# A transformer layer on one core: expert and scatter steps planned later, gate values per block, ordered first transfers, and attention blocks taken from two head groups in turn

## The chip, the cores and the metric

The kernel runs on one NeuronCore of a Trainium2 chip. The metric is the device time of one execution in microseconds. The kernel before took 696.95 us, the median of three runs (694.43 to 697.33).

## What is computed

One layer for 2048 tokens of width 256: x + attention(LN(x)) + FFN(LN(x)). Cut to what matters:

```python
xn = layernorm(x)
q, k, v = rope(xn @ Wq + bq), rope(xn @ Wk + bk), xn @ Wv + bv     # 16 heads, 4 key/value heads, D = 16
p = softmax(where(causal, q @ k.T * D**-0.5, min), axis=-1)
attn = (p @ v) @ Wo
probs = softmax(xn @ gate_w.T);  top 2 of 8 experts, weights normalised
moe = sum over the two: weight * ((silu(xn @ w_gate) * (xn @ w_up)) @ w_down)          # I = 176
shared = ((silu(xn @ sw_gate) * (xn @ sw_up)) @ sw_down) * sigmoid(xn @ shared_gate_w) # IS = 704
out = x + attn + moe + shared
```

## The kernel before, in words

**Order.** `plan()` (line 146) is a small list scheduler in Python. It holds one stream per kind of step, each bound to one engine (`streams`, from line 159), the cost of a step (`COST`, line 136, and `length`), a lag per engine, the landing times of a few transfers (`LANDS`) and the needs of a step (`needs`). Again and again it takes the step with the smallest `order` and moves that engine's clock. The order is the start time, plus biases (`BIAS`, line 102): FFN matmuls are pushed back when they are ahead of attention by share of work (weight 8000 ns, `lead` 0.85), scores when they are ahead of the exponentials (weight 3000 ns, less 400 ns). Two candidates with the same order are decided by their place in the dictionary, since the comparison is strict:

```python
            if best is None or order < best[0]:
                best = (order, start + ns, kind, engine, step, False)
```

In the dictionary `scatter` and `low_e` stand ahead of `causal`, and `causal` ahead of `low`; `take_e` stands ahead of `exp`. `build()` then writes each engine's program in the order of `steps`, with semaphores between engines; every engine and every DMA queue works through its own program in order.

**Start.** SyncE loads x in four pieces, then weights and tables; ScalarE's queue loads four pieces of the shared FFN weights (line 831) at once. GpSimd clears `k_z` of group 0 (769), `q_st`, `cmat`, `k_z` of group 1 (772) and `v_all` (773). SyncE writes zeros from the cleared `k_z` into the buffer of routed tokens. VectorE takes statistics of block 0 (four tiles) and of the rest, and normalises block by block (981, 985). ScalarE rounds the shared weights and GpSimd subtracts (`split`, `split_low`, 781).

**Projections.** For each of four blocks of 512 tokens TensorE transposes and projects; ScalarE adds biases, VectorE rotates (`rope`, 1025 and 1031), and SyncE saves queries and keys to DRAM and, for group 0, straight into `q_st` and `k_z`. Routing on VectorE (`route`, five parts) follows the last block's logits, with a softmax on ScalarE, which also gives the tanh of the shared gate for all tokens (866). GpSimd then issues 32 indirect DMAs that scatter the tokens to expert order (`scatter`, 793).

**Expert weights.** For each of 8 experts in turn: SyncE loads the raw weights into one landing buffer (`raw_e`, 697), ScalarE rounds them (`take_e`, 862), GpSimd subtracts (`low_e`, 786, one instruction each), SyncE saves the pair (`save_e`, 701).

**Attention.** 16 blocks of one head group (four heads) and 512 queries. Scores (`score`, 1269, and the mask 1272) go into two PSUM banks and VectorE takes their maxima (`max`, 1097). When all of a block's maxima are there, their negatives join the queries in `qte` (ring of four blocks), scores are made again transposed (`escore`, 1289), ScalarE takes the exponential (`exp`, 874), GpSimd clears the square on the diagonal (`causal`, 801) and TensorE multiplies with the values (`values`, 1303). So scores of later blocks can run ahead of exponentials by up to four blocks. A block (g, qb) is group g, query block qb, and has 16 (qb + 1) units of score and of exponential. `BLOCKS` orders them by group; groups share two buffers, and group g is loaded (`load_group`, 717, 719) when the last block of group g - 2 is out.

**FFN.** 8 shared chunks of 256 tokens with 6 tiles each, then 23 routed chunks with 2 tiles each: gate and up (1337), tanh on ScalarE (892), two products on VectorE (1141, 1149), rounding on ScalarE (899), the low half on GpSimd (`low`, 807), and the second matmul (1355). A chunk's result leaves by ScalarE (`chunk_out`, 908 shared, 913 routed). The first shared one waits for routing part 2 (the gate values) and for the last rotation, and the next chunk's second matmul waits for it.

**End.** GpSimd fetches the routed results (817), VectorE mixes them in (1159), and for each query block whose four groups are done TensorE transposes and projects (`lift` 1366, `project` 1375), and the rows are added and stored.

Of the kernel before, what the change touches and what calls it, by code (L numbers as in the profile page):

```python
# [7 lines left out]
P = 128  # L8
T = 2048
HID = 256  # L10
# [32 lines left out]
LANDINGS = 4  # L43
Y_RING = 4
# [14 lines left out]
LAST_BLOCKS = [qb for g, qb in BLOCKS if g == KV_HEADS - 1]  # L59
# [41 lines left out]
LANDS = {"load_e": 6000.0, "save_e": 6000.0, "raw_e": 3000.0}  # L101
BIAS = {"ffn": 8000.0, "ffn_late": -400.0, "lead": 0.85, "score": 3000.0, "score_first": 400.0, "early": 0.0}
# [8 lines left out]
def length(step, mode=None):  # L111
# [19 lines left out]
    if mode is not None and (kind in TILED) != (mode == "tiled"):  # L131
# [4 lines left out]
COST = {"negate": 1200, "causal": 640, "turn_max": 240, "join": 560, "out": 490, "turn_out": 440, "divide": 700,  # L136
        "gate": 4 * 118, "up": 4 * 118, "tanh": 300, "silu": 330, "hidden": 330, "high": 300, "low": 730,
        "down": 3 * 118, "rest": 3 * 118, "chunk_out": 580, "stats": 3200, "root": 400, "norm": 2000, "xpose": 600,
        "store_xt": 700, "rope": 1050, "evac": 620, "xround": 1000, "vstore": 560, "logit": 320, "route": 2700,
        "softmax": 400, "rank": 250, "split": 900, "split_low": 2300, "take_e": 1100, "low_e": 3400, "raw_e": 500, "raw_s": 500,  # L140
        "save_e": 500, "ones": 1800, "load_group": 450 * 2 * GROUP, "scatter": 1300, "load_e": 1500, "load_x": 500,
        "turn_x": 230, "take_x": 500, "save_y": 450, "fetch": 1300, "mix": 340, "load_xe": 450, "lift": 500,
        "lifted": 900, "project": 460, "at": 480, "resid": 340, "final": 600, "store": 450}


def plan():
# [3 lines left out]
    for b, (_, qb) in enumerate(BLOCKS):  # L150
        for i in range(TPB * qb, TPB * (qb + 1)):
            maxima += [("score", b, i, kb, h) for kb in range(qb + 1) for h in range(GROUP)]
        for j in range(key_tiles(b)):
# [12 lines left out]
        "vstore": ("dve", [("vstore", b) for b in tokens]), "logit": ("dve", [("logit", b) for b in tokens]),  # L166
        "rope": ("dve", [("rope", b, n) for b in tokens for n in range(KINDS)]),
# [8 lines left out]
        "low_e": ("pool", [("low_e", e) for e in range(E)]), "save_e": ("sp", [("save_e", e) for e in range(E)]),  # L176
        "ones": ("sp", [("ones",)]),
# [28 lines left out]
                   "save", "route", "softmax", "rank", "split", "split_low", "ones", "load_group", "scatter")  # L206
# [3 lines left out]
    clock = {"pe": 0.0, "dve": 0.0, "act": 0.0, "pool": 6000.0, "sp": 0.0}  # L210
# [11 lines left out]
    def needs(kind, n, step):  # L222
# [20 lines left out]
        if kind == "logit":  # L243
            return [("proj", step[1], 2 * KINDS + 1)]
        if kind == "rope":
            return [("evac", step[1], 2 * step[2] + 1)] + of("save", n - STAGE)
# [9 lines left out]
        if kind == "scatter":  # L256
            return [("route", 4), ("low_e", E - 1)]
# [6 lines left out]
        if kind == "raw_e":  # L264
            return of("low_e", n - 1) + [("split_low", PIECES_GU + PIECES_DN - 1)]
        if kind == "take_e":
            return of("raw_e", n) + of("save_e", n - 2)
        if kind == "low_e":
            return of("take_e", n)
        if kind == "save_e":  # L270
            return of("low_e", n)
        if kind == "ones":
            return [("raw_e", E - 1)]
        if kind == "load_group":
            g = step[1]
            return [("ones",), *streams["save"][1]] if g == 1 else [("out", 4 * (g - 1) - 1)]
        if kind == "turn_max":
            return [("negate", step[1])] + of("out", step[1] - QTE_RING)
        if kind == "score":
            g, qb = BLOCKS[step[1]]  # L280
            ready = [("load_group", g)] if g else [("save", b, m) for b in range(qb + 1) for m in range(2)]
            return of("turn_max", step[1] - AHEAD) + ready
# [18 lines left out]
        if kind == "load_x":  # L301
            c = step[1]
            return [("scatter", NT - 1, TOP - 1)] + ([("turn_x", c - 2)] if c - 2 >= SHARED else [])
# [40 lines left out]
        if kind == "lift":  # L344
            mixed = [("mix", *FETCHES[TOP * TPB * (n + 1) - 1])]
            return [("divide", 12 + n)] + ([("project", n - 1, 1)] if n else []) + mixed
# [14 lines left out]
    while True:  # L361
        best = None
        for kind, (engine, queue) in streams.items():
# [10 lines left out]
            if kind == "split":  # L374
                ready = 9000.0 + 500 * n
# [14 lines left out]
            order = start + ns - length(step)  # L390
            if kind in ffn_kinds:
# [43 lines left out]
def build(nc, a, out):  # L435
# [16 lines left out]
    with ExitStack() as ctx:  # L452
# [111 lines left out]
        s_zero, s_vone = sem("s_zero"), sem("s_vone")  # L564
        s_fill, s_ones = sem("s_fill"), [sem(f"s_ones{n}") for n in range(HALF)]
# [74 lines left out]
        def _(sp):  # L640
# [16 lines left out]
            sp.wait_ge(s_zero, 1)  # L657
# [3 lines left out]

            sp.wait_ge(s_zero, 4)
            zeros = k_z[:, 1, :, :].rearrange("p h t -> p (h t)")
            per = SLOTS * HID // P
            flat_s = scr_s.rearrange("(p r) c -> p (r c)", p=P)
            for n in range(2):
# [795 lines left out]
```

## Time and profile before

| | us |
|---|---|
| median of three runs | 696.95 (694.43 to 697.33) |
| profiled execution, its own time | 698.64 |
| span of its trace | 696.9 |
| TensorE matmul busy | 598.0 (86%) |
| VectorE busy | 525.9 (75%) |
| ScalarE busy | 453.3 (65%) |
| GpSimd busy | 223.9 (32%) |
| chain that ended last | TensorE 61%, VectorE 20%, ScalarE 7% |
| mean granted TensorE clock | 0.938 of full |

Busy times of TensorE are those of single, overlapping matmuls, joined; a TensorE that is busy all the time need not be at its peak. A wait names what ended it last.

### The profile page before, as it was taken

The page shows a single profiled execution, that of the slowest core. Times are in us where ns is not written, and L with a number is a line of the kernel's source. Part 1 is how long each engine was busy: PE and PEld are TensorE (multiplying, and loading weights), DVE is VectorE, ACT ScalarE, POOL GpSimd, SP SyncE. Part 2 cuts the span into 40 slices and gives each one's busy share as a digit, 9 for nine tenths or more (in the row PEclk, how much of TensorE's full clock was granted, in tenths as well). Part 3 has the DMA queues.
Part 4 walks back from the last instruction along what each step waited for, and adds up shares of the span by engine and source line. Part 5 has one row for each costly group of instructions (what it writes and reads, how often), then busy time and mean ns, then how long its engine had stood idle before and what let it go on. Part 6 is the DMA issues. An engine that isn't in the chain of part 4 may idle for free.

```text
span 696.9 us, 11769 instructions
## 1 busy us (share of the span) xinstructions
PE 598.0 (86%) x3858; PEld 346.6 (50%) x3924; DVE 525.9 (75%) x1151; ACT 453.3 (65%) x966; POOL 223.9 (32%) x253
## 2 busy tenths in 40 slices
PE   0287759988999999999999999999999998988782
PEld 0273443441466666666665656655566553333331
DVE  6758878999678887888768787778777778997011
ACT  1365641640177868677787786777878677978881
POOL 8441333477321211311212123211212125762221
PEclk9999975995699999999999999999999999999885
DMA  9334765551100000010055543655533532322001
GB/s 320 155 98 118 252 213 170 161 196 51 53 1 3 1 0 2 8 32 8 14 178 188 175 149 120 169 175 182 186 106 110 169 103 71 105 68 62 22 24 60
DMA packets 33387, 74.53 MB, mean 107 GB/s; under 512 B 4896, under 2 KB 25120, under 8 KB 28976
## 3 DMA queue, kind: packets, MB, share of 16 engines
q1 hardware_dynamic: 29920, 65.79, 28.9%
q0 software_dynamic: 2560, 6.30, 3.0%
q10 hardware_dynamic: 848, 1.70, 0.7%
q8 instruction: 31, 0.51, 0.3%
q14 instruction: 28, 0.23, 0.1%
HBM read 48.74 MB, written 24.51 MB: 105 GB/s over the span
## 4 chain that ended last, share of the span: by engine, by line
PE 61%; DVE 20%; ACT 7%; issue 6%; DMA 2%; POOL 2%; SPq 1%; POOLq 0%; ACTq 0%; DVEq 0%
PE ps_m L1269 16%; PE ps_e L1289 15%; PE ps_gu L1337 11%; DVE mx L1097 10%; PE ps_d L1355 9%; PE ps_o L1303 4%; ACT prob L874 4%; PE ps_m L1272 2%; DMA x_t<-scr_y,place 1%; PE ps_m L1312 1%; DVE work L1141 1%; DVE x_in L985 1%; DVE y_all L1025 1%; DVE work L1149 1%; DVE mean_b L968 1%
## 5 line engine op out<-in xcount | busy, mean ns | idle before, releaser
L1097 DVE TENSOR_REDUCE mx<-ps_m 128x1 f32<-128x512 f32 (+3 forms) x640 | 364.8, 606 | 45.4 <-PE ps_m L1272 19.9
L874 ACT ACTIVATE prob<-ps_e 128x512 bf16<-128x512 f32 (+3 forms) x640 | 315.5, 536 | 94.6 <-PE ps_o L1303 63.0
L1269 PE MATMUL ps_m<-k_z,q_st 128*128 128x512 bf16 (+3 forms) x603 | 215.4, 372 | 24.5 <-DVE mx L1097 18.3
L1289 PE MATMUL ps_e<-qte,k_z 128*128 128x512 bf16 (+3 forms) x614 | 205.2, 357 | 14.9 <-ACT prob L874 11.1
L807 POOL TENSOR_TENSOR h_lo<-work,h_hi 128x256 fp32r<-128x256 f32 x94 | 68.3, 731 | 269.4 <-ACT h_hi L899 269.1
L1269 PEld LDWEIGHTS ps_m<-k_z,q_st 128*128 128x128 bf16 x640 | 61.1, 97 | 126.5 <-DVE mx L1097 107.6
L1289 PEld LDWEIGHTS ps_e<-qte,k_z 128*128 128x128 bf16 x640 | 60.7, 97 | 90.8 <-ACT prob L874 68.2
L1141 DVE SCALAR_TENSOR_TENSOR work<-work,ps_gu 128x256 f32<-128x256 f32 x94 | 39.1, 416 | 49.4 <-ACT work L892 48.9
L1337 PE MATMUL ps_gu<-x_r,ws_gu 128*128 128x256 f32 x384 | 71.2, 318 | 1.7 <-DVE work L1149 1.5
L801 POOL TENSOR_SCALAR_AFFINE_SELECT prob<-prob 128x512 bf16<-128x512 bf16 x64 | 41.1, 643 | 97.5 <-ACT prob L874 97.2
L892 ACT ACTIVATE work<-ps_gu 128x256 f32<-128x256 f32 x94 | 36.0, 384 | 48.9 <-PE ps_gu L1337 45.9
L1337 PEld LDWEIGHTS ps_gu<-x_r,ws_gu 128*128 128x128 f32 x384 | 57.0, 202 | 8.9 <-issue 6.1
L1303 PE MATMUL ps_o<-prob,v_all 128*32 128x512 bf16 (+3 forms) x640 | 53.6, 363 | 5.3 <-POOL prob L801 1.7
L1272 PE MATMUL ps_m<-mask_m,ident 128*128 128x128 bf16 x256 | 56.9, 228 | 0.4 <-DVE mx L1097 0.3
L899 ACT CAST h_hi<-work 128x256 fp32r<-128x256 f32 x94 | 38.0, 410 | 28.3 <-PE ps_d L1355 15.7
L1337 PE MATMUL ps_gu<-x_c,we 128*128 128x256 f32 x368 | 51.3, 290 | 0.2 <-DVE work L1149 0.2
L1337 PEld LDWEIGHTS ps_gu<-x_c,we 128*128 128x128 f32 x368 | 46.2, 189 | 2.3 <-issue 1.1
L1355 PE MATMUL ps_d<-ws_dn,h_hi 128*128 128x256 f32 x192 | 44.9, 322 | 0.5 <-POOL h_lo L807 0.4
L1355 PE MATMUL ps_d<-we,h_hi 128*128 128x256 f32 x184 | 44.2, 328 | 0.6 <-ACT land L913 0.6
L1149 DVE TENSOR_TENSOR work<-ps_gu,work 128x256 f32<-128x256 f32 x94 | 38.0, 418 | 1.7 <-POOL h_lo L807 0.8
L817 POOL DMA_INDIRECT x_t<-scr_y,place x32 | 31.4, 981 | 13.8 <-issue 7.5
L1355 PEld LDWEIGHTS ps_d<-ws_dn,h_hi 128*128 128x128 f32 x192 | 32.1, 195 | 5.5 <-issue 1.9
(132 smaller groups left out, 545.4 us busy)
## 6 DMA issues: line engine op xcount, KB each, us to landing
we<-scr_w SPq DMA_DIRECT2D x23, 1216.0 KB, 5.9
scr_w<-we SPq DMA_DIRECT2D x8, 1216.0 KB, 7.3
scr_y<-land SPq DMA_DIRECT2D x23, 256.0 KB, 6.1
land<-in_wex SPq DMA_DIRECT2D x8, 608.0 KB, 4.7
scr_s<-k_z SPq DMA_DIRECT2D x2, 1472.0 KB, 9.8
land<-scr_s SPq DMA_DIRECT2D x23, 128.0 KB, 2.1
x_in<-in_x SPq DMA_DIRECT2D x8, 256.0 KB, 3.9
out<-y_all SPq DMA_DIRECT2D x8, 256.0 KB, 2.1
```

Source lines behind the costliest of these rows:

```text
L801: nc.gpsimd.affine_select(out=square, in_=square, pattern=[[0, GROUP], [1, P]], compare_op=ALU.is_ge, fill=0.0, base=0, channel_multiplier ...
L807: nc.gpsimd.tensor_tensor(h_lo[:, n % F_RING, :], h_sb[:, n % 2, :], h_hi[:, n % F_RING, :].bitcast(F32), ALU.subtract).then_inc(lo_ok, 1)
L874: nc.scalar.activation(prob[:, n % P_RING, off:], ps_e[:, n % E_BANKS, off:], ACT.Exp, scale=SCALE).then_inc(e_exp, 1)
L1097: nc.vector.tensor_reduce(mx[:, i % TPB, h, kb:kb + 1], ps_m[:, slot % M_BANKS, 0:width(i, kb)], AX.X, ALU.max).then_inc(m_free, 1)
L1141: nc.vector.scalar_tensor_tensor(out=act_g[:, n % 2, :], in0=tanh[:, n % 2, :], scalar=1.0, in1=s_gu(gu_no[("gate", *step[1:])])[:, 0:SUB] ...
L1149: nc.vector.tensor_tensor(h_sb[:, n % 2, :], s_gu(gu_no[("gate", *step[1:])])[:, SUB:2 * SUB], act_g[:, n % 2, :], ALU.mult).then_inc(h_ok, 1)
L1269: mm = pe.matmul(bank, q_st[:, g % HALF, i * P:(i + 1) * P], k_z[:, g % HALF, h, kb * BLK:kb * BLK + w], start=True, stop=kb < qb)
L1272: mm = pe.matmul(bank[:, w - P:w], ident[:, :], mask_m[:, :], start=False, stop=True)
L1289: mm = pe.matmul(ps_e[:, n % E_BANKS, off:], k_z[:, BLOCKS[b][0] % HALF, h, j * P:(j + 1) * P], qte[:, b % QTE_RING, off:], start=True, st ...
L1303: mm = pe.matmul(ps_o[ROW * h:ROW * (h + 1), off:], v_all[:, j, BLOCKS[b][0], :], prob[:, nth[("exp", b, j, h)] % P_RING, off:], start=(j ...
L1337: mm = pe.matmul(ps_gu[:, slot, g, :], w_gate_up(c, which, k, g, t), x_of(c, k), start=(k == 0 and which == 0), stop=(k == KT - 1 and whic ...
L1355: mm = pe.matmul(ps_d[:, m, :], hp[:, n % F_RING, tokens], w_down(c, which, t), start=(t == 0 and m == 0 and i == 0), stop=(t == tiles_of( ...
```

## The change

The blocks are taken from two groups at a time, and the last uses of a group and the completion of a query block are worked out from that order. Expert loads are planned after all saves, the subtraction of an expert's weights is cut in four, scatters no longer wait in the plan for the expert weights, and these steps (`LATER`) get 700 ns added to their order. Biases and costs have new numbers; statistics, normalisation and rotation are planned as not overlapping GpSimd. ScalarE issues its weight loads only when x has landed; VectorE clears `k_z` of group 0, and GpSimd clears that of group 1 only after the last rotation. The shared gate is worked out per block of 512 tokens.

```diff
-BLOCKS = [(g, qb) for g, order in enumerate(((0, 1, 2, 3), (3, 1, 2, 0), (0, 2, 3, 1), (3, 2, 1, 0)))
-          for qb in order]
+BLOCKS = [(0, 0), (0, 1), (0, 2), (1, 0), (1, 1), (0, 3), (1, 3), (1, 2),
+          (2, 3), (2, 2), (3, 3), (3, 2), (2, 1), (3, 1), (2, 0), (3, 0)]
...
-BIAS = {"ffn": 8000.0, "ffn_late": -400.0, "lead": 0.85, "score": 3000.0, "score_first": 400.0, "early": 0.0}
+BIAS = {"later": 700, "shared": 0, "ffn": 2000, "ffn_late": 0, "lead": 0.75, "score": 1500, "score_first": 200, "early": 0}
...
+        "low_e": 2800 / E_PARTS + 60, "raw_e": 500, "raw_s": 1000, "save_e": 500, "zero": 3600, "fill": 1000, "ones": 1800,
+        "load_group": 480 * 2 * GROUP, "scatter": 980, "load_e": 1500, "load_x": 500, "turn_x": 225, "take_x": 500,
...
+LATER = ("low_e", "scatter", "take_e", "zero")
+SHARES_PORT = ("stats", "norm", "rope")
...
         if kind == "scatter":
-            return [("route", 4), ("low_e", E - 1)]
+            return [("route", 4), ("fill",)]
...
         if kind == "raw_e":
-            return of("low_e", n - 1) + [("split_low", PIECES_GU + PIECES_DN - 1)]
+            return of("low_e", E_PARTS * n - 1) + [("split_low", PIECES_GU + PIECES_DN - 1), ("save", NB - 1, KINDS - 1)]
...
-            return [("ones",), *streams["save"][1]] if g == 1 else [("out", 4 * (g - 1) - 1)]
+            return [("ones",), *streams["save"][1]] if g == 1 else [("out", LAST_OF[g - HALF])]
...
-            return [("rest", c, tiles_of(c) - 1), ("route", 2)] + ([("save_y", c - 2)] if c - 2 >= SHARED else [])
+            return [("rest", c, tiles_of(c) - 1), *([("gates", c // 2), ("rope", NB - 1, KINDS - 1)] if c < SHARED else [])] + ([("save_y", c - 2)] if c - 2 >= SHARED else [])
...
+            if kind in SHARES_PORT:
+                ready = max(ready, clock["pool"])
...
+            if kind in LATER:
+                order += BIAS["later"]
...
-            nc.gpsimd.memset(k_z[:, 0, :, :].rearrange("p h t -> p (h t)").bitcast(F32), 0.0).then_inc(s_zero, 1)
...
-            nc.gpsimd.memset(k_z[:, 1, :, :].rearrange("p h t -> p (h t)").bitcast(F32), 0.0).then_inc(s_zero, 1)
...
+                    cols = slice(n * E_ALL // E_PARTS, (n + 1) * E_ALL // E_PARTS)
+                    nc.gpsimd.tensor_tensor(we[e % 2][:, 1, cols], raw_e[:, cols], we[e % 2][:, 0, cols].bitcast(F32),
                                             ALU.subtract).then_inc(s_low_e, 1)
+                if step[0] == "zero":
+                    after(pool, s_rope, ("rope", NB - 1, KINDS - 1))
+                    nc.gpsimd.memset(k_z[:, 1, :, :].rearrange("p h t -> p (h t)").bitcast(F32), 0.0)\
+                        .then_inc(s_zero, 1)
...
+            act.wait_ge(s_x[NB - 1], 16)
             for n in range(LANDINGS):
...
+                if step[0] == "tanh_b":
+                    b = step[1]
+                    tiles = slice(TPB * b, TPB * (b + 1))
+                    after(act, s_logit, ("logit", b))
+                    nc.scalar.activation(gate[:, 0, tiles], lg[:, tiles, E], ACT.Tanh, scale=0.5).then_inc(s_tanh_b, 1)
...
-                    nc.scalar.activation(gate[:, 0, :], lg[:, :, E], ACT.Tanh, scale=0.5).then_inc(s_soft, 1)
...
                     if c < SHARED:
+                        after(act, s_gates, ("gates", c // 2))
                         if c == 0:
-                            after(act, s_route, ("route", 2))
                             after(act, s_rope, ("rope", NB - 1, KINDS - 1))
...
+            nc.vector.memset(k_z[:, 0, :, :].rearrange("p h t -> p (h t)").bitcast(F32), 0.0).then_inc(s_kz, 1)
...
+                    nc.vector.tensor_scalar(gate[:, 1, tiles], gate[:, 0, tiles], 1.0, 0.25, ALU.add,
+                                            ALU.mult).then_inc(s_gates, 1)
```

## Rows read from the trace of the kernel before

**Rows 1.** Windows: us busy of PE, PEld, DVE, ACT, POOL; clock, DMA, GB/s

```profile
98.00:123.00 25.00, 18.73 (x68) 8.43 (x69) 21.41 (x55) 3.11 (x5) 7.05 (x5) 0.59 0.65 211
151.60:184.20 32.60, 25.92 (x75) 5.92 (x75) 29.30 (x53) 0.38 (x1) 20.59 (x23) 0.58 0.20 64
200.00:550.00 350.00, 339.05 (x2379) 216.14 (x2422) 281.52 (x573) 266.55 (x593) 70.61 (x102) 1.00 0.31 98
579.00:640.00 61.00, 53.43 (x319) 20.42 (x326) 55.95 (x122) 51.28 (x98) 36.47 (x38) 1.00 0.30 87
640.00:682.20 42.20, 32.35 (x181) 13.12 (x182) 4.48 (x12) 34.18 (x76) 12.29 (x16) 0.84 0.08 26
```

**Rows 2.** Chain of waits from 200 to 550 us, shares by line

```profile
by line: PE ps_e L1289 22.3%; PE ps_m L1269 21.3%; PE ps_gu L1337 17.3%; PE ps_d L1355 14.1%; PE ps_o L1303 6.5%; DVE mx L1097 3.4%; issue 3.4%; ACT prob L874 2.9%; PE ps_m L1272 2.4%; PE ps_gu L1320 1.3%; PE ps_m L1312 1.1%; DVE work L1141
```

**Rows 3.** Timeline of GpSimd and ScalarE: first and last scatter of 32, what follows

```profile
134.82 1.14 POOL L793 DMA_INDIRECT scr_s<-x_in,place  x1 [0.17 <-issue]
...
174.14 0.96 POOL L793 DMA_INDIRECT scr_s<-x_in,place  x1 [0.31 <-issue]
175.11 1.23 POOL L801 TENSOR_SCALAR_AFFINE_SELECT prob<-prob 128x512 bf16<-128x512 bf16 x2
...
184.25 0.66 ACT L874 ACTIVATE prob<-ps_e 128x256 bf16<-128x256 f32 x2 [32.27 <-PE ps_o L1303]
```

**Rows 4.** Windows of the maxima alone, line 1097

```profile
98.00:123.00 25.00, 15.06 (x27) 0.59 0.65 211
...
151.60:184.20 32.60, 28.33 (x49) 0.58 0.20 64
...
200.00:550.00 350.00, 224.59 (x390) 1.00 0.31 98
```

**Rows 5.** Windows of the exponentials alone, line 874

```profile
640.00:682.20 42.20, 30.15 (x68) 0.84 0.08 26
```

**Rows 6.** Timeline of the start, VectorE and GpSimd

```profile
6.89 3.52 POOL L772 MEMSET k_z<- 128x4096 f32 x1
...
7.08 5.10 DVE L968 CAST mean_b<-mv 128x4 bf16<-128x4 f32 x1
...
10.35 1.81 POOL L773 MEMSET v_all<- 128x2048 bf16 x1
...
17.35 0.17 DVE L968 CAST mean_b<-mv 128x12 bf16<-128x12 f32 x1
...
18.91 4.05 DVE L985 TENSOR_SCALAR x_in<-x_in,rstd 128x256 bf16<-128x256 bf16 x4
18.93 3.56 POOL L781 TENSOR_TENSOR ws_gu<-land,ws_gu 128x768 fp32r<-128x768 f32 x2 [1.71 <-ACT ws_gu L856]
...
24.34 0.87 DVE L985 TENSOR_SCALAR x_in<-x_in,rstd 128x256 bf16<-128x256 bf16 x4
```

**Rows 7.** Timeline: the last rotation, the first shared output

```profile
80.36 0.42 DVE L1031 TENSOR_TENSOR o_all<-y_all 128x512 bf16<-128x512 bf16 x1
...
92.64 0.83 ACT L908 ACTIVATE y_all<-ps_d,gate 128x256 f32<-128x256 f32 x2
```

**Rows 8.** The expert casts: waits (us, times, longest) and their group of instructions

```profile
ACT we L862 <- DMA land<-in_wex: 9.3, 2, 7.5
...
L862 ACT CAST we<-land 128x1216 fp32r<-128x1216 f32 x8 | 9.6, 1202 | 9.3 <-DMA land<-in_wex 9.3
```

**Rows 9.** Windows of the maxima and of the exponentials, first 200 us

```profile
0.00:200.00 200.00, 82.33 (x147) 0.85 0.46 156
...
0.00:200.00 200.00, 22.92 (x50) 0.85 0.46 156
```

**Rows 10.** SyncE's timeline, and a DMA issue with its time to landing

```profile
294.35 0.37 SPq L738 DMA_DIRECT2D land<-scr_s  x1
...
298.90 0.33 SPq L717 DMA_DIRECT2D q_st<-scr_q  x1
...
k_z<-scr_k SPq DMA_DIRECT2D x12, 64.0 KB, 4.9
```

More of the change, by code:

```diff
@@ L133, in length @@
     return ns
[L136 to L143, printed above, removed]
+COST = {"negate": 1000, "causal": 645, "turn_max": 230, "join": 530, "out": 500, "turn_out": 440, "divide": 640,
+        "gate": 4 * 118, "up": 4 * 118, "tanh": 300, "silu": 330, "hidden": 332, "high": 300, "low": 730,
+        "down": 3 * 118, "rest": 3 * 118, "chunk_out": 560, "stats": 2400, "root": 250, "norm": 1800, "xpose": 620,
+        "store_xt": 690, "rope": 1150, "evac": 590, "xround": 1000, "vstore": 560, "logit": 400, "route": 2700,
+        "tanh_b": 200, "gates": 100, "softmax": 300, "rank": 250, "split": 800, "split_low": 1800, "take_e": 1150,
+        "low_e": 2800 / E_PARTS + 60, "raw_e": 500, "raw_s": 1000, "save_e": 500, "zero": 3600, "fill": 1000, "ones": 1800,
+        "load_group": 480 * 2 * GROUP, "scatter": 980, "load_e": 1500, "load_x": 500, "turn_x": 225, "take_x": 500,
+        "save_y": 500, "fetch": 1000, "mix": 400, "load_xe": 500, "lift": 480, "lifted": 900, "project": 450,
+        "at": 480, "resid": 400, "final": 650, "store": 500}
+LATER = ("low_e", "scatter", "take_e", "zero")
+SHARES_PORT = ("stats", "norm", "rope")
 def plan():
@@ L205, in plan @@
     early_kinds = ("stats", "root", "norm", "xpose", "store_xt", "proj", "evac", "xround", "vstore", "logit", "rope",
-                   "save", "route", "softmax", "rank", "split", "split_low", "ones", "load_group", "scatter")
+                   "save", "route", "softmax", "rank", "split", "split_low", "fill", "ones", "load_group", "tanh_b", "gates")
     late_kinds = ("lift", "lifted", "project", "at", "resid", "final_dve", "final_pool")
@@ L302, in needs @@
             c = step[1]
-            return [("scatter", NT - 1, TOP - 1)] + ([("turn_x", c - 2)] if c - 2 >= SHARED else [])
+            return [("scatter", NT - 1, TOP - 1), ("low_e", E - 1, E_PARTS - 1)] + ([("turn_x", c - 2)] if c - 2 >= SHARED else [])
         if kind == "turn_x":
@@ L373, in plan @@
                 ready = 7000.0
-            if kind == "split":
-                ready = 9000.0 + 500 * n
+            if kind == "split" and n < LANDINGS:
+                ready = 12000.0 + 1000 * n
             if kind in M_KINDS:
@@ L390, in plan @@
             order = start + ns - length(step)
+            if kind in ffn_kinds and step[1] < SHARED:
+                order -= BIAS["shared"]
             if kind in ffn_kinds:
@@ L660, in _ @@
                     .then_inc(s_ones[0], 16)
[L662 to L666, printed above, removed]
-                sp.dma_start(flat_s[:, n * per // 2:(n + 1) * per // 2], zeros[:, 0:per // 2]).then_inc(s_fill, 16)
             for step in steps:
@@ L699, in _ @@
                     e = step[1]
-                    sp.wait_ge(s_low_e, e + 1)
+                    sp.wait_ge(s_low_e, E_PARTS * (e + 1))
                     sp.dma_start(scr_w[e], we[e % 2][:, :, :].rearrange("p s n -> p (s n)").bitcast(F32))\
                         .then_inc(s_save_e[e % 2], 16)
+                if step[0] == "fill":
+                    sp.wait_ge(s_zero, 3)
+                    zeros = k_z[:, 1, :, :].rearrange("p h t -> p (h t)")
+                    per = SLOTS * HID // P
+                    flat_s = scr_s.rearrange("(p r) c -> p (r c)", p=P)
+                    for n in range(2):
+                        sp.dma_start(flat_s[:, n * per // 2:(n + 1) * per // 2], zeros[:, 0:per // 2])\
+                            .then_inc(s_fill, 16)
                 if step[0] == "ones":
@@ L713, in _ @@
                     if g >= HALF:
-                        after(sp, o_copied, ("out", NB * (g - 1) - 1))
+                        after(sp, o_copied, ("out", LAST_OF[g - HALF]))
                     for h in range(GROUP):
@@ L1055, in _ @@
                         nc.vector.tensor_tensor(share[:, s, :], top[:, s, :], top[:, 3, :], ALU.mult)
-                    nc.vector.tensor_scalar(gate[:, 1, :], gate[:, 0, :], 1.0, 0.25, ALU.add, ALU.mult)
                     nc.vector.tensor_tensor(taken[:, :, :], first[:, :, :], second[:, :, :], ALU.add).then_inc(s_route, 1)
```

68 lines of the change are left out of this document (44 added, 24 removed).

## The prediction

> **What bounds the kernel now.** I read the windows of all engines first, then the chain of waits of the long middle, then the timelines of the places where they disagree. From 200 to 550 us TensorE is busy 339 of 350 us at the full granted clock, VectorE 282, ScalarE 267, GpSimd 71 [rows 1]. The chain of that stretch runs over TensorE for 86% of its time, over VectorE's maxima for 3% [rows 2]. So there the kernel is a TensorE pipe that the other engines keep fed. The rest is different. Between 98 and 123 us ScalarE works 3 of 25 us and between 151.6 and 184.2 us 0.4 of 32.6, with TensorE's clock granted at 0.59 and 0.58, that is mostly at 1.2 GHz, after it had nothing to run but score matmuls that each wait for a bank [rows 1]. From 640 us on VectorE is done, and ScalarE's exponentials alone set the pace [rows 1].
>
> The second hole has one cause that can be read off. GpSimd issues 32 scatters in a row from 134.82 to 174.14 us, one every 1.27 us (39.3 us over 31 steps), and the next thing in its queue is a causal select [rows 3]. ScalarE's next exponential comes at 184.25 us, after 32.3 us in which it waited for value matmuls, which waited for that select [rows 3]. In the planner this is a tie: a scatter and a ready select both start at GpSimd's clock, the comparison is strict, and "scatter" stands ahead of "causal" and "low" in the dictionary, so all 32 win.
>
> **The change part by part.** Sum against the profiled execution, 698.64 us; the median of the runs is 1.69 us lower, so what is taken off is taken off 696.95.
>
> Later scatters, expert weights in quarters. `LATER` adds 700 to the planned order of these steps, so a select or a low half that is ready wins the tie. In the hole VectorE took 49 maxima [rows 4]. What were they worth? In the middle, 390 maxima went with 23.7% of 350 us of chain (score and mask), 0.213 us each [rows 2, 4]; 49 are 10.4 us, and 22.2 of 32.6 us were lost. By VectorE, busy 29.3 us there, only 3.3 us were lost [rows 1]. I take 19, near the first, because the stretch that inherits those scores is TensorE's. The work that moves out of the hole, 32 scatters (some 40 us of GpSimd) and part of 8 expert casts (1.2 us of ScalarE each) with their subtractions [rows 8], goes beside a TensorE-bound stretch in which GpSimd is idle four fifths and ScalarE a quarter [rows 1]: nothing, and up to 9.6 us (8 x 1.2) if ScalarE's cover is gone. Three more GpSimd instructions per expert cost no chain time. The clock comes back with the work and is not counted again.
>
> Smaller biases. FFN steps are held back by 2000 instead of 8000 per unit of imbalance, scores by 1500 instead of 3000, so TensorE is left waiting for a preferred score less often. Its place is 98 to 123 us: 27 maxima [rows 4] are worth 5.8 us by the same price, so up to 19.2 us; VectorE is busy 21.4 of 25 us with them and with routing [rows 1], so 3.6 us by it. Routing must be done by somebody first, so I stay near VectorE: 6.
>
> Gate values per block. The first shared output on ScalarE comes at 92.64 us behind routing; the last rotation ends at 80.78 us, the remaining condition [rows 7]. Up to 11.9 us earlier, but the FFN's ring could run ahead in the meantime, and what came next in the queue was routing: 3, between 0 and 11.9. Four small tanh and four small gate steps replace one of each, beside other work: nothing.
>
> Ordered start. VectorE's first cast lasts 5.10 us against 0.17 us for its twin at 17.35, and ends when GpSimd's memset of v_all does; the scaling of the first block takes 4.05 us against a GpSimd subtraction that starts beside it, the next block's 0.87 [rows 6]. Taking one 3.52 us memset off GpSimd and putting off the other brings GpSimd's last large memset forward by 7 us: 4.9 us off, 8.1 with the second collision too, 0 if VectorE's new memset or late weights eat it. That memset runs while VectorE has no data; its nearest row is GpSimd's of a tile as large, 3.52 us. I take 5, the first collision, since the subtractions of the split weights now fall into the scaling of the blocks. The Trainium skill (SBUF — State Buffer, section "Who interferes with whom") says the shared port pair is locked for a whole instruction by whoever issues first; by it the sum would be 5 where the subtractions still come first and 8 where they do not.
>
> Block order. The last select-heavy block now comes twice, (2,0) and (3,0). From 640 to 682.2 us, 68 exponentials take 42.2 us with ScalarE idle 8.0 of them [rows 1, 5] over about three blocks: one more such block is 2.7, I add 3, between -8 and +8. The two group loads lose slack. A group's buffer used to be free 160 units before the next use, now 112, and scores run ahead by 97 units at 200 us (147 maxima against 50 exponentials) [rows 9]. One load, eight issues of some 0.46 us from 298.90 on, is out after 3.7 us and lands 4.9 us later [rows 10]: 8.6 us, against 15 units of 0.9 us (350 us over 390), 13 us. A lead longer by five units would lay it bare; I add 2, between 0 and 17.2 (both loads bare). SyncE's expert loads and fill move behind the saves; the first routed chunk is turned only at about 294 us [rows 10], so nobody waits for them.
>
> Sum: -19 - 6 - 3 - 5 + 3 + 2 = -28. 698.64 becomes 670.6; against the median, **669 us**.
>
> **The rivals.** (a) VectorE pays. It is 80% busy in the middle, and 56 of 61 us from 579 to 640 [rows 1]; if its sum is the bound, the holes were not holes, for it worked through both. Then 5 (start) + 3.6 + 3.3 - 3 - 2 = 7 us: 690. Against it speaks the chain [rows 2]. The Trainium skill (Perfetto Trace Analysis, section "Identifying the Most-Contended Engine") holds matmul busy time for a bad measure and occupancy for a fair one on the others; by that rule VectorE comes first and 690 is the time.
>
> (b) Slower: the expert casts become the new hole, on ScalarE. Each `take_e` stands in its queue ahead of exponentials and tanh, and waits for a weight load that SyncE issues only when the last quarter of the expert before is subtracted. Two of eight waited before, 9.3 us in all, 7.5 the longest [rows 8], while ScalarE had little else to do; now it has. At 3.5 us each (28/8) the gain is gone; at 5 us it is 709, at 7.5 us 729. For it: quarters put behind selects lengthen that loop. Against it: the planner allows 5.8 us (0.5 + 2.3 + 3.0) between issue and cast.
>
> (c) The starvation stays: a scatter is planned at 0.98 us and comes every 1.27 [rows 3], so GpSimd falls behind its order by 9 us over 32 and ready selects wait again. The 19 us are lost: 688.
>
> **How the numbers follow.** Forecast 0.52, its own range 645 to 685; (a) 0.20; (b) 0.17; (c) 0.11. A measurement of this kernel tells about 0.5% from no change, so faster is below 693.5 and slower above 700.4. Forecast and most of (a) and (c) are faster: 0.52 + 0.13 + 0.08 = 0.73. Same: 0.07 + 0.02 + 0.01 of (b) = 0.10. Slower: (b) and the rest, 0.17. The range runs from 642, two thirds of the way to all the upper bounds together (41 us below the forecast), to 706: it takes in (a) and (c) and the mild end of (b), and leaves out about 0.12 of (b) and 0.05 below.
>
> **What would show it.** Right: no ScalarE gap above some 5 us after 120 us; scatters spread with selects and low halves between them; the clock at full from about 110 us on; the first output multiply near 80; the first cast at 0.2 us. Wrong: the idle time before the expert cast well over 9.3 us; a score waiting for a group load; VectorE above 90% in the middle with TensorE waiting for maxima; a tail of exponentials after the last maximum longer than 42 us.

## Result and profile after

The changed kernel takes **679.53 us** (median of four runs, 678.16 to 679.85) against 696.85 for the kernel before on the same chip: a ratio of 0.975, 95% interval 0.973 to 0.978, so 17 us faster. The profiled execution took 679.68 us, its trace spans 678.0. The forecast was 669, its range 642 to 706. The direction and the place were right, and 10 us of the gain are missing.

Windows of all engines in the trace after; the first three have the times of [rows 1], though not the same work in them, the last two frame what came in the holes' place (columns: us from and to, length, then busy us of PE, PEld, DVE, ACT and POOL with the instructions in brackets, granted clock, DMA share, GB/s).

```profile
98.00:123.00 25.00, 22.78 (x144) 14.01 (x146) 22.42 (x50) 14.13 (x30) 19.57 (x23) 1.00 0.14 48
151.60:184.20 32.60, 31.83 (x223) 20.00 (x224) 29.58 (x64) 24.40 (x48) 10.76 (x14) 1.00 0.33 111
200.00:550.00 350.00, 336.17 (x2317) 210.39 (x2357) 282.72 (x566) 262.33 (x574) 74.34 (x106) 1.00 0.36 121
...
59.00:82.00 23.00, 11.57 (x63) 10.48 (x62) 19.33 (x65) 4.69 (x11) 9.29 (x9) 0.71 0.71 257
82.00:131.00 49.00, 41.43 (x256) 24.89 (x261) 39.58 (x84) 24.80 (x54) 38.60 (x44) 0.95 0.20 53
```

Both holes of [rows 1] are gone: ScalarE works 14 of 25 us and 24 of 32.6, and the granted clock there is 1.00 instead of 0.59 and 0.58. But TensorE stands elsewhere. From 59 to 82 us it is busy half of the time at a granted clock of 0.71, and from 82 to 131 it misses 7.6 of 49 us while GpSimd is busy 38.6. The middle is as it was.

The chain of waits says what the end waited for. After, in 59 to 131 us and, as in [rows 2], in 200 to 550:

```profile
by line: POOL scr_s L822 29.4%; issue 12.6%; PE ps_gu L1379 10.9%; PE ps_m L1311 7.8%; PE ps_d L1397 5.8%; DVE mx L1137 5.5%; POOL h_lo L836 4.0%; PE ps_e L1331 3.8%; DVE gate L1056 3.7%; DVE work L1189 1.7%; DVE work L1181 1.5%; POOL prob 
...
by line: PE ps_m L1311 19.8%; PE ps_e L1331 18.1%; PE ps_gu L1379 16.9%; PE ps_d L1397 13.3%; DVE mx L1137 8.6%; PE ps_o L1345 5.4%; issue 4.9%; ACT prob L908 4.5%; PE ps_m L1314 1.7%; DVE work L1181 1.2%; DVE work L1189 1.0%; PE ps_m L1354
```

The scatters (line 822) are no longer a solid block in front of the exponentials, but they hold 29.4% of the chain of these 72 us, 21 us. That share says where they stand, not what they cost: in the run below in which all 32 stand in one row (e1), the chain of the same 72 us shows no scatter, because it runs over the maxima that TensorE and VectorE work off meanwhile:

```profile
by line: DVE mx L1137 28.6%; PE ps_m L1311 17.5%; issue 9.8%; PE ps_gu L1379 6.4%; PE ps_e L1331 4.3%; POOL we L811 4.2%; DVE gate L1056 3.7%; DVE work L1181 2.5%; PE ps_m L1314 1.7%; ACT we L892 1.5%; DVE work L1189 1.5%; PE ps_o L1345 1.5
```

The timeline of GpSimd, and the exponential that comes late behind it, show how they stand (columns: start, length, what, idle time before it and who ended that):

```profile
82.44 1.14 POOL L822 DMA_INDIRECT scr_s<-x_in,place  x1 [0.17 <-issue]
83.89 0.97 POOL L822 DMA_INDIRECT scr_s<-x_in,place  x1 [0.30 <-issue]
86.29 0.64 POOL L830 TENSOR_SCALAR_AFFINE_SELECT prob<-prob 128x512 bf16<-128x512 bf16 x1 [1.44 <-ACT prob L908]
87.09 0.98 POOL L822 DMA_INDIRECT scr_s<-x_in,place  x1 [0.16 <-issue]
...
108.72 0.99 POOL L822 DMA_INDIRECT scr_s<-x_in,place  x1 [0.17 <-issue]
...
127.69 0.95 POOL L822 DMA_INDIRECT scr_s<-x_in,place  x1 [0.30 <-issue]
128.66 1.42 POOL L836 TENSOR_TENSOR h_lo<-work,h_hi 128x256 fp32r<-128x256 f32 x2
...
131.71 0.60 ACT L908 ACTIVATE prob<-ps_e 128x512 bf16<-128x512 f32 x1 [4.71 <-PE ps_e L1331]
```

Where [rows 3] had 32 scatters in a row, selects and low halves now stand between them at first; but from 108.72 to 127.69 us 16 follow each other, one every 1.26 us, and the low half behind them starts without any idle time, so it had been ready. ScalarE then waits 4.71 us. The list of waits from 118 to 142 us (total, times, longest) ties the two together: VectorE waits for the low half, TensorE's FFN matmul for VectorE, and the exponential for the score behind that matmul.

```profile
ACT prob L908 <- PE ps_e L1331: 5.0, 2, 4.7
...
DVE work L1189 <- POOL h_lo L836: 4.3, 3, 3.9
PE ps_gu L1379 <- DVE work L1189: 4.3, 1, 4.3
```

By 200 us the windows of maxima and of exponentials count (against 147 and 50 in [rows 9]):

```profile
0.00:200.00 200.00, 90.25 (x167) 0.92 0.39 125
...
0.00:200.00 200.00, 46.37 (x98) 0.92 0.39 125
```

The last rotation starts at 58.62 us ([rows 7]: 80.36).

### The profile page after: what moved, and what is told of

Same layout as the page of the kernel before. It is cut to its first block, busy times and chain, and to the rows that moved or that the text cites. A ratio compares the mean times of both kernels' runs of the same rounds, so it can differ in the third digit from the quotient of the medians.

```text
span 678.0 us, 11807 instructions
## 1 busy us (share of the span) xinstructions
PE 581.3 (86%) x3857; PEld 344.1 (51%) x3924; DVE 525.4 (78%) x1155; ACT 456.0 (67%) x969; POOL 224.2 (33%) x276
## 4 chain that ended last, share of the span: by engine, by line
PE 60%; DVE 15%; issue 8%; POOL 6%; ACT 6%; DMA 2%; SPq 1%; another core or an unknown queue 0%; POOLq 0%; ACTq 0%; DVEq 0%
PE ps_m L1311 15%; PE ps_e L1331 14%; PE ps_gu L1379 12%; PE ps_d L1397 9%; DVE mx L1137 6%; ACT prob L908 4%; PE ps_o L1345 4%; POOL scr_s L822 3%; POOL x_t L846 2%; DMA x_t<-scr_y,place 2%; PE ps_m L1314 2%; PE ps_gu L1263 1%; PE ps_m L1354 1%; DVE x_in L1016 1%; DVE y_all L1066 1%
## 5 line engine op out<-in xcount | busy, mean ns | idle before, releaser
L1311 PE MATMUL ps_m<-k_z,q_st 128*128 128x512 bf16 (+3 forms) x600 | 203.8, 356 | 19.2 <-DVE mx L1137 12.3
L1379 PE MATMUL ps_gu<-x_r,ws_gu 128*128 128x256 f32 x384 | 73.4, 320 | 15.7 <-DVE work L1189 15.4
L1379 PEld LDWEIGHTS ps_gu<-x_r,ws_gu 128*128 128x128 f32 x384 | 57.3, 199 | 23.4 <-issue 19.7
L1181 DVE SCALAR_TENSOR_TENSOR work<-work,ps_gu 128x256 f32<-128x256 f32 x94 | 38.7, 413 | 30.9 <-ACT work L926 30.7
L1314 PE MATMUL ps_m<-mask_m,ident 128*128 128x128 bf16 x256 | 55.2, 222 | 2.6 <-DVE mx L1137 1.9
L1397 PE MATMUL ps_d<-ws_dn,h_hi 128*128 128x256 f32 x192 | 47.9, 337 | 0.5 <-ACT y_all L942 0.5
L1397 PE MATMUL ps_d<-we,h_hi 128*128 128x256 f32 x184 | 40.5, 312 | 0.0
L846 POOL DMA_INDIRECT x_t<-scr_y,place x32 | 30.9, 966 | 13.0 <-issue 6.7
```

The source lines that it names most:

```text
L846: pool.indirect_dma_start(y_got[:, i % Y_RING, :], None, scr_y[:, :], bass.IndirectOffsetOnAxis(ap=place[:, s, n:n + 1], axis=0))\
L1181: nc.vector.scalar_tensor_tensor(out=act_g[:, n % 2, :], in0=tanh[:, n % 2, :], scalar=1.0, in1=s_gu(gu_no[("gate", *step[1:])])[:, 0:SUB] ...
L1311: mm = pe.matmul(bank, q_st[:, g % HALF, i * P:(i + 1) * P], k_z[:, g % HALF, h, kb * BLK:kb * BLK + w], start=True, stop=kb < qb)
L1314: mm = pe.matmul(bank[:, w - P:w], ident[:, :], mask_m[:, :], start=False, stop=True)
L1379: mm = pe.matmul(ps_gu[:, slot, g, :], w_gate_up(c, which, k, g, t), x_of(c, k), start=(k == 0 and which == 0), stop=(k == KT - 1 and whic ...
L1397: mm = pe.matmul(ps_d[:, m, :], hp[:, n % F_RING, tokens], w_down(c, which, t), start=(t == 0 and m == 0 and i == 0), stop=(t == tiles_of( ...
```

## The experiments

Each kernel was compared with the kernel before on its own chip. To set two such ratios against each other I take their difference times 697 us; the uncertainty is the root of the summed squares of their half intervals. The changed kernel stands at 0.9754.

| run | ratio, 95% interval | against the changed kernel, us |
|---|---|---|
| e1 late steps not late | 0.9913 (0.9879 to 0.9948) | +11.1, within 3.0 |
| e2 old block order | 0.9702 (0.9666 to 0.9738) | -3.6, within 3.1 |
| e3 old biases | 0.9806 (0.9770 to 0.9841) | +3.6, within 3.1 |
| e4 before, late steps late | 0.9829 (0.9795 to 0.9864) | (-11.9 against before) |
| e5 old start | 0.9794 (0.9772 to 0.9816) | +2.8, within 2.4 |
| e6 outputs wait for routing | 0.9740 (0.9722 to 0.9758) | -1.0, within 2.2 |
| e7 maxima over half the columns | 0.9591 (0.9572 to 0.9610) | -11.4, within 2.3 |
| e8 no mask matmuls | 0.9675 (0.9655 to 0.9695) | -5.5, within 2.3 |
| e9 scatter and fetch costs as measured | 0.9590 (0.9564 to 0.9617) | -11.4, within 2.6 |
| e10 e9, old block order, routing spread | 0.9471 (0.9447 to 0.9495) | -19.7, within 2.5 |
| e11 low halves of experts whole | 0.9706 (0.9680 to 0.9732) | -3.3, within 2.6 |
| e12 scatter cost as measured | 0.9631 (0.9611 to 0.9651) | -8.6, within 2.3 |

**The late steps, undone (e1).**

```diff
-BIAS = {"later": 700, ...
+BIAS = {"later": 0, ...
```

> Of the changed kernel (679.5 us), only the 700 that scatters, expert casts and quarters are put off by goes back to 0, so ties go to them again. Theory of the tie: a long row of scatters comes back to back, selects wait behind it, TensorE stands for some 20 to 30 us, and the time rises by the 19 us of the prediction's term, to 698 (692 to 702). Rival, VectorE is the bound and a hole costs only what VectorE leaves idle in it: +3, 683.

Measured 692.0 us: +11, between the two theories, at the lower end of the first one's range. The hole is back. Timeline of GpSimd and ScalarE, and a window from the first scatter to the select:

```profile
81.20 1.14 POOL L822 DMA_INDIRECT scr_s<-x_in,place  x1 [5.78 <-DVE owner L1132]
...
120.52 0.96 POOL L822 DMA_INDIRECT scr_s<-x_in,place  x1 [0.30 <-issue]
...
124.62 1.21 POOL L830 TENSOR_SCALAR_AFFINE_SELECT prob<-prob 128x512 bf16<-128x512 bf16 x2
...
126.07 0.66 ACT L908 ACTIVATE prob<-ps_e 128x256 bf16<-128x256 f32 x2 [33.38 <-PE ps_o L1345]
...
81.20:124.60 43.40, 32.75 (x118) 11.13 (x121) 36.19 (x70) 6.21 (x13) 33.93 (x36) 0.63 0.22 62
```

It is the hole of [rows 3] again, 33.38 us of waiting instead of 32.27, at a granted clock of 0.63. So the tie made it. What is open here is why closing a hole of that length gives 11 us and not 19.

**The late steps alone, on the kernel before (e4).**

```diff
+LATER = ("low_e", "scatter", "take_e")
...
+            if kind in LATER:
+                order += 700
```

> The kernel before (696.9 us) with one thing added: scatters, expert casts and their subtractions are put off by 700 in the planned order, all else as before. Theory of the tie: the hole from 151.6 to 184.2 us is gone, -19, 678 (674 to 684). Rival, VectorE is the bound: -3, 694.

Measured 686.3 us: -11.9 again, and again between. The windows of the maxima and of the exponentials, up to 140 and up to 200 us, and the group of the rotations (last figures: first and last start):

```profile
0.00:140.00 140.00, 31.29 (x61) 0.88 0.46 157
0.00:200.00 200.00, 81.71 (x147) 0.91 0.44 150
...
0.00:140.00 140.00, 10.93 (x24) 0.88 0.46 157
0.00:200.00 200.00, 36.22 (x75) 0.91 0.44 150
...
L1034 DVE TENSOR_TENSOR o_all<-y_all x12: 417/424/839, 50.1 to 88.3; 128x512 bf16<-128x512 bf16 x8, 64x512 bf16<-64x512 bf16 x4
```

By 200 us it is level in maxima with [rows 9] and 25 exponentials ahead. But its last rotation starts at 88.3 us, 8 us after that of [rows 7], and at 140 us it was behind: 61 maxima and 24 exponentials, where the trace before has 76 and 32. So the other planned order lost work at the start, which may have hidden part of what the closed hole gave; how much is not shown, and why the start moved was not looked into. The kernel before plans a scatter at 1300 ns, so here a scatter cost that is too low is not what is missing.

**The planner's cost of a scatter (e9, e12).** The diff also sets `scatter` from 1300 to 980 and `fetch` from 1300 to 1000 ns, while the trace shows 1.27 us from one scatter to the next.

```diff
-        ... "scatter": 980, ... "fetch": 1000, ...
+        ... "scatter": 1270, ... "fetch": 1270, ...
```

> Of the changed kernel, only two costs of the planner are set to what the trace shows between one and the next: scatter 1270 for 980 and fetch 1270 for 1000 ns. The third rival of the prediction (GpSimd falls behind its order, so ready selects wait again) has left 16 scatters in a row, 108.7 to 128.7 us, and a pause of TensorE of some 5 us behind them. If that is the price of the wrong cost: 3 to 6 faster than the changed kernel, 675. If the pause is made up later: within 2 of it.

Measured 668.3 us: 11.4 faster, nearly twice the upper end of the first theory. Then the scatter alone, with the fetch left at 1000:

> The changed kernel with the planner's scatter at 1270 ns and its fetch left at 1000: the ninth experiment halved. That one was 10 us of work ahead at 200 us already and ended 11.4 ahead, so the scatter's cost alone should bring 8 to 11, 669 to 672. Rival: the fetch's cost owns most, as the scatters' lead is given back by the end: 676 or more.

Measured 672.8 us: -8.6, as the first theory says; the fetch's cost is the other 2.9, within 2.3. In e12 the window that GpSimd held in the changed kernel, the end of its longest row of scatters with what follows, and the chain of 59 to 131 us:

```profile
82.00:131.00 49.00, 47.51 (x308) 28.17 (x307) 45.66 (x96) 28.59 (x64) 36.40 (x42) 0.99 0.16 45
...
119.49 0.96 POOL L822 DMA_INDIRECT scr_s<-x_in,place  x1 [0.30 <-issue]
121.14 1.56 POOL L836 TENSOR_TENSOR h_lo<-work,h_hi 128x256 fp32r<-128x256 f32 x2 [0.68 <-ACT h_hi L933]
...
by line: PE ps_m L1311 21.1%; DVE mx L1137 15.1%; PE ps_gu L1379 14.8%; PE ps_e L1331 8.5%; issue 5.9%; PE ps_d L1397 3.9%; DVE work L1189 3.8%; DVE gate L1056 3.7%; PE ps_o L1345 2.4%; DVE work L1181 2.1%; PE ps_m L1314 1.9%; ACT work L926
```

GpSimd does about as much (36.4 us), but TensorE is busy 47.5 of 49 us instead of 41.4, and the scatters have left the head of the chain. Twelve scatters still follow each other (105.58 to 119.49 us), but the low half behind them now waits 0.68 us for ScalarE: it was not ready, and the row held up nothing. With a cost that is 0.3 us short per scatter the planner takes GpSimd for free up to 9 us (32 times 0.29) before it is, and orders the other engines' work by that. Between e1, the whole hole, and e12, no hole, lie 0.0282, or **19.7 us, within 2.8**: as much as the prediction's term, of which the change took 11.1. The two differ in the 700 and in the scatter's cost; that all of the 19.7 is the hole's is argued, not shown, since a cost moves other steps too.

**Biases (e3).**

```diff
-"ffn": 2000, "ffn_late": 0, "lead": 0.75, "score": 1500, "score_first": 200
+"ffn": 8000, "ffn_late": -400, "lead": 0.85, "score": 3000, "score_first": 400
```

> Of the changed kernel, only the planner's biases go back (FFN 8000, -400, lead 0.85; score 3000 and 400); the 700 of the late steps stays. The prediction's term: +6, 685.5. Rival, seen in the trace after: the last rotation came 21 us earlier, and if that is the work of the smaller FFN bias and is worth its time, FFN steps go ahead of the projections again, the last rotation is back near 80 us, and the time rises by 12 to 20, to 692 to 700.

Measured 684.5 us: +3.6 within 3.1, so the term of 6 holds in its uncertainty and the rival does not. The rival's sign is there without its price. The last rotation of e3:

```profile
77.63 0.42 DVE L1072 TENSOR_TENSOR o_all<-y_all 128x512 bf16<-128x512 bf16 x1
```

The larger FFN bias puts FFN tiles in front of the projections. Taking them out brings the rotations 19 us forward, but the time falls by 3.6 only, so most of these 19 us are no gain: the tiles have to be done later. A milestone that comes earlier is worth only what was not pushed behind it.

**Block order (e2).**

```diff
-BLOCKS = [(0, 0), (0, 1), (0, 2), (1, 0), ...
+BLOCKS = [(g, qb) for g, order in enumerate(((0, 1, 2, 3), (3, 1, 2, 0), (0, 2, 3, 1), (3, 2, 1, 0)))
+          for qb in order]
```

> Of the changed kernel, only the order of the attention blocks goes back to one head group at a time. The prediction's terms (block order +3, lost slack of the group loads +2) say that this saves 5: 674.5. Rival: keeping two groups in work is part of the gain, because the first group's next blocks must wait for later tokens at the start: it costs 3 to 8, 683 to 687.

Measured 676.6 us: -3.6 within 3.1. Two groups in work at a time cost about what the two terms said (+5 together); the rival falls. The tail, where the first term looked for it, agrees: from the last maximum to the start of the last exponential it is 34.4 us in the changed kernel (627.4 to 661.8) and 30.9 in e2 (624.5 to 655.4).

**Start (e5).**

```diff
-            nc.vector.memset(k_z[:, 0, ...
-            act.wait_ge(s_x[NB - 1], 16)
+            nc.gpsimd.memset(k_z[:, 0, ...
```

> Of the changed kernel, only the start goes back: the memset of the first half of k_z is again GpSimd's first instruction instead of VectorE's, and ScalarE's weight loads go out at once instead of after the last tokens have landed. The planned order stays. The prediction's term: VectorE's first cast takes 5 us again, the last rotation comes 5 us later, and the time rises by 5 (bounds 0 to 8.1). Rival: what is late at the start is caught up before the routing chain, which waits for all tokens anyway: within 2.

Measured 683.4 us: +2.8 within 2.4, between the two. Timelines of VectorE and GpSimd, first of the changed kernel:

```profile
6.92 0.17 DVE L1003 CAST mean_b<-mv 128x4 bf16<-128x4 f32 x1
15.13 3.57 POOL L805 TENSOR_TENSOR ws_gu<-work,ws_gu 128x768 fp32r<-128x768 f32 x2 [9.44 <-ACT ws_gu L886]
15.21 5.52 DVE L1016 TENSOR_SCALAR x_in<-x_in,mean_f 128x256 bf16<-128x256 bf16 x4
...
18.65 1.80 POOL L805 TENSOR_TENSOR ws_gu<-land,ws_gu 128x768 fp32r<-128x768 f32 x1
...
58.62 0.43 DVE L1072 TENSOR_TENSOR o_all<-y_all 128x512 bf16<-128x512 bf16 x1
```

and of e5:

```profile
7.35 1.38 DVE L1002 CAST mean_b<-mv 128x4 bf16<-128x4 f32 x1
...
16.47 5.62 DVE L1019 TENSOR_SCALAR x_in<-x_in,rstd 128x256 bf16<-128x256 bf16 x4
...
61.75 0.42 DVE L1071 TENSOR_TENSOR o_all<-y_all 128x512 bf16<-128x512 bf16 x1
```

The first cast takes 0.17 us, as announced, but the second collision stayed: a scaling step of 0.87 us takes 5.5 in both kernels. In e5 the first cast loses only 1.2 us, not the 4.9 of [rows 6], because the group 1 memset, still put off in e5, no longer stands in that row. Its statistics of the later blocks start at 9.93 us, after 0.75 us of waiting for x, and at 7.34 in the changed kernel. Its last rotation comes 3.1 us later, and about that much reaches the end. So e5 undoes the start in part: what putting off the memset is worth was not tried. It is not free, for it now runs beside the gate step in front of the routing, which takes 2.75 us where its three earlier ones take 0.17:

```profile
59.11 3.52 POOL L815 MEMSET k_z<- 128x4096 f32 x1 [23.34 <-DVE o_all L1072]
...
59.90 2.75 DVE L1056 TENSOR_SCALAR gate<-gate 128x4 f32<-128x4 f32 x1
```

**Outputs of the shared chunks (e6).**

```diff
+                        after(act, s_route, ("route", 2))
```

> Of the changed kernel, only one wait comes back: an output of a shared chunk waits again for the third part of the routing, beside its own gate values. The prediction's term: +3 (bounds 0 to 11.9). Rival, from the trace after, where TensorE stands during the routing chain whatever the outputs do: nothing.

Measured 679.7 us: no difference. The wait is not the last one: the first output multiply of the changed kernel comes at 105.44 us, some 25 us behind the end of the routing (80.5), so the FFN itself is later than the wait that was taken away.

**Quarters (e11).**

```diff
-E_PARTS = 4
+E_PARTS = 1
```

> Of the changed kernel, only the subtraction of an expert's low halves is one instruction of some 2.8 us again instead of four of 0.84 us. The parts undone so far leave some 15 us of the gain without an owner, unless they count for more together than alone. If the quarters own them (a select or low half waits 0.84 us at most behind one instead of 2.8): 8 to 15 slower, 688 to 695. If not: within 3, and the missing part lies in how the parts work together.

Measured 677.1 us, 3.3 faster within 2.6. The quarters, which I had costed at nothing, are no gain here and rather a small loss. They don't own the part that the runs before this one had left without an owner.

**What bounds the middle (e7, e8).** Two changes that leave the planned order as it is. In e7 a maximum covers the first half of its columns:

```diff
-ps_m[:, slot % M_BANKS, 0:width(i, kb)],
+ps_m[:, slot % M_BANKS, 0:width(i, kb) // 2],
```

> Of the changed kernel, each maximum reads only the first half of its score columns, so the shift of the softmax is taken over half of the keys. By the rows after (684 ns for 512 columns, 418 for 256, 286 for 128) this takes some 145 us of 525 off VectorE and nothing off TensorE; the order of the work stays. Rival (VectorE's sum is the bound): the time falls by well over half of that, to 600 or less. Theory (TensorE is the bound of the middle): it falls by VectorE's share of the chain, 15% of 678 us times 145/525, which is 28 us, to about 652.

Measured 669.3 us, -11.4. In e8 the mask matmul behind a diagonal score is left out:

```diff
-                    if kb == qb:
-                        mm = pe.matmul(bank[:, w - P:w], ident[:, :], mask_m[:, :], start=False, stop=True)
```

> Of the changed kernel, the 256 mask matmuls behind the scores of the diagonal tiles are left out, so a maximum there is taken over later keys too; the causal selects stay. This takes 256 matmuls of 128 columns off TensorE (219 ns each by their rows, 98 ns by the weight load that goes with each: 25 to 56 us) and nothing off VectorE. Theory (TensorE is the bound): the time falls by 15 to 25 us, to 655 to 665. Rival (VectorE's sum is the bound): it falls by less than 4.

Measured 675.1 us, -5.5. The first part of the page of the changed kernel, of e7 and of e8, then the chain of the middle in e7:

```profile
PE 581.3 (86%) x3857; PEld 344.1 (51%) x3924; DVE 525.4 (78%) x1155; ACT 456.0 (67%) x969; POOL 224.2 (33%) x276
...
PE 579.4 (87%) x3924; PEld 346.2 (52%) x3924; DVE 401.7 (60%) x1155; ACT 454.3 (68%) x969; POOL 223.0 (33%) x276
...
PE 581.9 (86%) x3668; PEld 330.9 (49%) x3668; DVE 524.1 (78%) x1155; ACT 455.5 (68%) x969; POOL 224.1 (33%) x276
...
by line: PE ps_e L1331 22.4%; PE ps_m L1311 19.7%; PE ps_gu L1379 17.8%; PE ps_d L1397 14.6%; PE ps_o L1345 5.9%; issue 4.9%; ACT prob L908 4.7%; PE ps_m L1314 1.5%; POOL x_t L846 1.1%; PE ps_gu L1362 1.0%; PE ps_m L1354 0.9%; POOL h_lo L83
```

VectorE's busy time falls by 124 us (525.4 to 401.7) and the time by 11.4, a tenth: VectorE's sum is not the bound. The maxima held 8.6% of the chain of the middle, 30 us; now they hold none that shows, and TensorE's lines have taken most of their place. But TensorE is not all of it either, since halving the maxima still gave 11.4 us. e8 gave 5.5, under the first theory's bounds and a little over the rival's. Its 25 to 56 us of TensorE were an estimate that the trace does not bear out: the weight loads fall by 13.2 us, the joined busy time of the matmuls not at all (581.3 and 581.9; 67 matmul records are missing in the trace of the changed kernel). How much of TensorE's time e8 sets free is therefore open; the mask matmuls (line 1314) held 1.7% of the chain of the middle, 6 us. Both theories of these two runs were too simple. A share of the chain says who was last, not what is won when he is faster: for the mask the two were close, for the maxima they were not.

**A faster version (e10).** Costs as in e9 with the routing at 3600 ns, blocks as in e2, and the five parts of the routing each behind a later maximum:

```diff
         if kind == "route":
-            return [("logit", NB - 1)] if n == 0 else ...
+            return [("max", *maxima[80 + 8 * n][1:])] + (
+                [("logit", NB - 1)] if n == 0 else ...
```

> The changed kernel with one head group at a time (as in the second experiment, 676.6), the two costs of the ninth, the routing's cost at 3600 for 2700 ns, and the five parts of the routing on VectorE each held back until 80, 88, 96, 104 and 112 maxima are done, instead of all ahead of the 17th. Theory: in 59 to 82 us TensorE is busy 11.6 of 23 us because FFN products and maxima stand behind the routing in VectorE's queue; spread out, up to 11.4 of these come back, VectorE's 18 us of routing cost some 8% of it later (the share that the halved maxima gave back), so -8 to -10: 667. Rival: the stretch is short of anything else to run, and the routing costs the same later: 676.

Measured **660.0 us** (659.69 to 661.15), 0.947 of the kernel before. Windows, with the times of the last two of the changed kernel's, and the chain from 59 to 131 us:

```profile
59.00:82.00 23.00, 20.29 (x132) 13.95 (x130) 21.02 (x45) 10.84 (x27) 11.19 (x13) 0.93 0.64 217
82.00:131.00 49.00, 46.50 (x324) 31.28 (x324) 44.37 (x97) 31.41 (x68) 21.75 (x30) 1.00 0.45 145
...
by line: DVE mx L1138 21.7%; PE ps_gu L1380 19.8%; PE ps_m L1312 16.6%; PE ps_d L1398 8.9%; PE ps_e L1332 8.4%; issue 3.8%; DVE gate L1057 3.7%; POOL h_lo L837 3.1%; DVE work L1190 2.9%; PE ps_o L1346 2.3%; PE ps_m L1315 1.8%; ACT prob L909
```

TensorE is busy 20.3 of the 23 us instead of 11.6, at a granted clock of 0.93 instead of 0.71: the standing time of 59 to 82 us was the routing in VectorE's queue. The other changes do not fill this stretch: TensorE is busy 11.7 of these 23 us in e9 and 10.6 in e2; the routing's cost was not changed without its spread. The gain over e9 is 0.0119, 8.3 us within 2.5. If the block order brings here the 3.6 us of e2, 4.7 are left for the routing, half of what I expected of it; the two were not run apart.

## Why the prediction was right, and where it was short

**Late steps, -19.** Right in mechanism, and probably in size, but not all of it was collected. The hole was the tie's (e1), and from the whole hole to none lie 19.7 us (e1 to e12). The change took 11.1, and the rest came when the planner was no longer told that a scatter takes 0.98 us. That low cost is my rival (c), and the step that failed is how I set it up: I had the number (1.27 against 0.98 [rows 3]) and made it an alternative that takes all 19 us or nothing, at 0.11, where it should have been a term that is certain and takes part. It takes 8.6 us, and the fetch's cost, which I had not read in the diff as a change at all, 2.9. Against a size of 19 stands e4: at the old cost of 1300 ns the late steps took 11.9 us off the kernel before, and that its later start hid the rest is not shown. With both costs mended the changed kernel is at 668.3. That this is the forecast is partly luck, because the smaller terms were off as well.

**Price of a score, 0.213 us.** The price led to 22.2 us as a bound and 19 as the value, and e1 against e12 agrees with the value. Its reason, that the middle is TensorE's alone, is not borne out by e7: halving VectorE's maxima gave 11.4 us.

**Smaller biases, -6.** Measured -3.6 within 3.1 (e3). **Gate values, -3.** Nothing within 2.2 (e6): the FFN is later than the wait that this part removes, probably by another term of the same sum, the smaller bias; with the old biases it was not tried. **Ordered start, -5.** -2.8 within 2.4 for the part that e5 undoes. The sum took the first collision off and left the second as it was; it grew instead, from 4.05 us with two subtractions in the row [rows 6] to 5.52 with three, and the memset that was put off met the routing.

**Block order and group loads, +3 and +2.** +3.6 within 3.1 together (e2). The list of waits names no group load in front of a score, so the second term is rather nothing; the tail, 3.5 us longer than in e2, is the first. **Quarters at nothing.** +3.3 within 2.6 (e11).

**The sum.** Undone one by one, the parts come to 11.1 + 3.6 + 2.8 - 1.0 - 3.6 - 3.3 = 9.6 us, and the whole change is 17. The 7.5 us between are within the uncertainty: the changed kernel's interval enters this difference five times, which with those of the six runs makes about 10 us. Whether anything is missing is therefore not shown. (The low scatter cost is not subtracted a second time: e1 was run with it. That it costs nothing where all ties go to the scatters anyway was not tried.) Not tried alone were the other edited costs, the plan without overlap of VectorE with GpSimd, and the zeroing behind the rotations; and parts may be worth more together than one by one. This stays open.

**Rival (a), VectorE pays, 690.** Fallen: a quarter of VectorE's work away gives a tenth of that in time (e7). The rule of the Trainium skill (Perfetto Trace Analysis, section "Identifying the Most-Contended Engine"), by which VectorE would come first, does not order this kernel. **Rival (b), the expert cast as the new hole.** Did not come: no wait of that cast is in the list of waits after, where [rows 8] had 9.3 us.

**Signs.** Right: ScalarE's longest gap after 120 us is 4.71 us; selects between the scatters, though only for the first half; the clock (1.00 from 98 to 123 us, 0.98 from 131 to 200); the first cast; after the last maximum at 627.4 us the last exponentials start at 661.8, 34 us, under the 42 named. VectorE is at 81% in the middle. Wrong: the first output multiply near 80. And a sign that I had not named showed what was left: a low half that starts without idle time behind 16 scatters, and TensorE standing for it.

## What to carry to other kernels

Where a program's order comes from a cost table, every edit of the table is a term of the sum: hold each cost against the distance from one start to the next in the trace, not against the busy time of the instruction. Here a cost that was too low did not show as a wait of its own; it showed as ready work behind the under-costed queue. And do not price a milestone that comes earlier before asking which work was pushed behind it.

## What the hardware showed that I had not expected

An indirect DMA is busy for 0.96 us on GpSimd, but the next one starts only 1.26 to 1.27 us after it: 0.30 us of "issue" lie between, after each scatter that follows another.

A collision of VectorE with GpSimd is paid once for every GpSimd instruction that stands in a row. The scaling that starts at 15.21 us is four instructions; their group in the changed kernel (ns shortest, median and longest, then first and last start in us):

```profile
L1016 DVE TENSOR_SCALAR x_in<-x_in,mean_f x4: 274/1822/1841, 15.2 to 20.5; 128x256 bf16<-128x256 bf16 x4
```

Three of them take as long as the subtraction beside each (1.8 us), the fourth 0.27, so the two engines take turns, instruction by instruction. The Trainium skill (SBUF — State Buffer, section "Who interferes with whom") says that the port pair is held for one whole instruction, and these rows agree. What I had missed is the count: taking the memset away from the first cast, with three subtractions now behind each other, leaves 4.65 us for VectorE to pay at the next place (5.52 for a step of 0.87).
